# Experts stage: result places carried with the rows, per-tile scatter and 128-row biases, with a reordered last batch of masked attention

**Trace summary.** The page is one execution under the profiler, slowest core; times in us unless marked ns, Lnnn a source line. Parts: engine busy times, 40 slices in busy tenths (PEclk is TensorE's granted clock), DMA queues, the critical chain, the costliest instruction groups (busy, mean ns, idle before and its releaser), DMA issues. The chain is left out here.

```text
span 1840.9 us, 31104 instructions
## 1 busy us (share of the span) xinstructions
PE 1630.5 (89%) x13037; PEld 1251.2 (68%) x13037; DVE 953.4 (52%) x1635; ACT 655.3 (36%) x970; POOL 259.2 (14%) x174
## 2 busy tenths in 40 slices
PE   6997868999747999999999999999977999995877
PEld 3455645666546887878787888878765777772555
DVE  3235555766443555556554646465446835524555
ACT  2223333665322343525253334434244222221232
POOL 0003113000130000000000000000002433323741
PEclk9998978999868999999999999999987999996788
DMA  9952064878342120303021221213003221215400
GB/s 347 374 172 92 13 248 172 312 284 290 113 156 72 37 73 19 91 1 91 19 73 37 55 55 44 66 28 86 2 2 126 81 95 67 70 36 167 146 14 24
DMA packets 91356, 195.49 MB, mean 106 GB/s; under 512 B 11201, under 2 KB 46657, under 8 KB 82898
## 3 DMA queue, kind: packets, MB, share of 16 engines
q1 hardware_dynamic: 87538, 181.45, 30.3%
q0 software_dynamic: 3680, 12.06, 2.0%
HBM read 182.47 MB, written 11.01 MB: 105 GB/s over the span
## 5 line engine op out<-in xcount | busy, mean ns | idle before, releaser
L1745 PE MATMUL cross_ps_r<-cross_T_hi,kv_wk_hi 128*128 128x400 f32 (+1 forms) x512 | 185.3, 362 | 16.3 <-ACT cross_keys L1556 10.6
L1639 DVE CUSTOM_DVE_ANT_0 cross_pr<-cross_ps_s,cross_mask 128x400 f32<-128x400 f32 (+2 forms) x256 | 134.6, 570 | 91.8 <-PE cross_ps_s L1765 91.4
L1745 PE MATMUL cross_ps_r<-cross_T_lo,kv_wk_hi 128*128 128x400 f32 (+1 forms) x512 | 178.0, 348 | 0.0
L1745 PE MATMUL cross_ps_r<-cross_T_hi,kv_wk_lo 128*128 128x400 f32 (+1 forms) x512 | 177.6, 347 | 0.0
L1754 PE MATMUL cross_ps_r<-kv_wv_hi,cross_T_hi 128*128 128x512 f32 (+1 forms) x416 | 170.0, 409 | 0.0
L1754 PE MATMUL cross_ps_r<-kv_wv_lo,cross_T_hi 128*128 128x512 f32 (+1 forms) x416 | 163.9, 394 | 0.0
L1556 ACT ACTIVATE cross_keys<-cross_ps_r,cross_bk 128x400 f32<-128x400 f32 (+1 forms) x128 | 76.1, 596 | 246.4 <-PE cross_ps_r L1745 246.4
L1754 PE MATMUL cross_ps_r<-kv_wv_hi,cross_T_lo 128*128 128x512 f32 (+1 forms) x416 | 163.7, 393 | 0.0
L1575 ACT ACTIVATE cross_pT<-cross_ps_r 128x512 f32<-128x512 f32 (+1 forms) x192 | 92.3, 514 | 159.3 <-PE cross_ps_r L1777 158.6
L1629 DVE TENSOR_TENSOR cross_vals<-cross_ps_r,cross_bv 128x512 f32<-128x512 f32 (+1 forms) x104 | 71.6, 689 | 144.1 <-PE cross_ps_r L1754 141.5
L1777 PE MATMUL cross_ps_r<-all_ident,cross_pr 128*128 128x128 f32 (+1 forms) x832 | 120.3, 283 | 14.7 <-DVE cross_pr L1655 9.2
(11 more groups left out here) (326 smaller groups left out, 3164.8 us busy)
## 6 DMA issues: line engine op xcount, KB each, us to landing
moe_raw<-in_w SPq DMA_DIRECT2D x48, 1024.0 KB, 6.3
ctx_raw_T<-in_ctxT SPq DMA_DIRECT2D x24, 1024.0 KB, 14.1
kv_raw_T<-in_ctxT SPq DMA_DIRECT2D x48, 400.0 KB
ctx_rows_first<-in_ctxN SPq DMA_DIRECT2D x8, 1024.0 KB, 9.7
att_raw_v<-in_a_wv SPq DMA_DIRECT2D x8, 1024.0 KB, 5.9
att_raw_o<-in_a_wo SPq DMA_DIRECT2D x16, 512.0 KB, 4.5
kv_raw_T<-in_ctxT SPq DMA_DIRECT2D x16, 402.0 KB
cross_mask<-in_mask SPq DMA_DIRECT2D x16, 400.2 KB, 4.9
```

Of the source, the lines that this page charges most:

```text
L1639: dve.tensor_tensor_reduce(pr[:, h, cols], ps_s[:, h, 0:CHV[c]], neg[:, cols], 1.0, LOW, ALU.add, ALU.max, cmax[:, h, c:c + 1]).then_inc(m ...
L1745: mm = pe.matmul(ps_r[:, at, 0:CHW[c]], w, t, start=(k == 0 and n == 0), stop=(k == KT - 1 and n == 2))
```

**Starting point.**

| | before |
|---|---|
| median of 3 runs | 1842.01 us (1841.67 to 1845.07) |
| the profiled execution | 1842.62 us, span 1840.9 us |
| mean granted TensorE clock | 0.936 of full speed |
| TensorE busy | 1630.5 us (89%) |
| VectorE busy | 953.4 us (52%) |
| ScalarE busy | 655.3 us (36%) |
| GpSimd busy | 259.2 us (14%) |

**Task.**

```python
# layer 0, experts (8 experts, 2 for each of the 512 tokens, and one shared expert)
scores = softmax(xt @ gate_w.T)
top_vals, top_idx = top_k(scores, 2)
combine = sum(one_hot(top_idx, 8) * top_vals[..., None], axis=1)
for W1, B1, W2, B2, W3, B3, c in experts:
    h = silu(xt @ W1 + B1) * (xt @ W3 + B3)
    y += c[:, None] * (h @ W2 + B2)
z = (silu(xt @ sw1 + sb1) * (xt @ sw3 + sb3)) @ sw2 + sb2
x = x + y + z

# layer 1, masked attention to the context, 16 heads of 32
logits = einsum('bhqd,bhkd->bhqk', q, k) / sqrt(32) + (1 - mask) * -1e9
attn = softmax(logits) * group_prob
out = einsum('bhqk,bhkd->bhqd', attn, v) @ wo + wo_b
```

**Modification.** In the experts stage a row in the slots becomes 528 numbers wide: its normalized values, and in column 512 the place to which its result belongs, numbered 1 to 1024 by token and choice. For every tile of slots GpSimd reads that column, turns an empty slot's 0 into a spare place, and writes the results straight to their places with one indirect store; at the end SyncE and ScalarE each fetch four tiles with plain loads. The store of a tile is issued behind the load of the tile two ahead. The zeros go to the slots during the normalization ahead of the first self-attention. `bias` and `picks` have 128 rows where they had 64, and `picks` is a ring of 8 sets. The router's steps stand earlier on VectorE, the slots are given ahead of unit 1, and the first hidden product is taken before the shared expert's third matrix is split.

In masked attention the last batch has an order of its own: value rows 8 to 12 come on TensorE after the scores of the second group, and the copies of that group's transposes are shared by ScalarE and VectorE.

```diff
+ROW = D + 16
...
-        to_slots = nc.dram_tensor(f"{stage}_to_slots", ((NR + MORE) * P, D), F32).ap()
-        of_slots = nc.dram_tensor(f"{stage}_of_slots", ((NR + MORE) * P, D), F32).ap()
-        RAW, XS = 4, 2
+        results = nc.dram_tensor(f"{stage}_results", (1 + 2 * TOK + (NR + MORE) * P, D), F32).ap()
+        RAW, XS, PICKS = 4, 2, 8
         raw = [m.sb(f"raw{i}", [P, KT, D]) for i in range(RAW)]
         w_hi = [m.sb(f"w_hi{i}", [P, 2, KT, D], F32R) for i in range(3)]
         w_lo = [m.sb(f"w_lo{i}", [P, 2, KT, D], F32R) for i in range(3)]
-        bias = m.sb("bias", [S, 3, D], F32R)
-        picks = m.sb("picks", [S, SETS, P], F32R)
-        pick = m.sb("pick", [S, SETS])
-        b_sb, b2_sb = m.sb("b", [P, 2, NE, KT]), m.sb("b2", [NE, D])
+        bias = m.sb("bias", [P, 3, D], F32R)
+        picks = m.sb("picks", [P, PICKS, P], F32R)
+        pick = m.sb("pick", [P, SETS])
...
-        xs = m.sb("xs", [P, XS, D])
+        xs = m.sb("xs", [P, XS, ROW])
+        spare, goes_f, goes = m.sb("spare", [P, NR + MORE]), m.sb("goes_f", [P, 2, NR + MORE]), m.sb("goes", [P, NR + MORE], I32)
...
+        def load_results(eng, c):
+            for s in range(2):
+                eng.wait_ge(y_stored[s], 16 * ((NR + MORE + 1 - s) // 2))
+            for t in range(NT):
+                at = 1 + c * TOK + t * P
+                eng.dma_start(raw[c][:, t, :], results[at:at + P, :]).then_inc(gathered[t], 16)
...
-            sp.wait_ge(constant, 1)
-            every = to_slots.rearrange("(j p) d -> p j d", p=P)
-            sp.dma_start(every, zeros.unsqueeze(1).to_broadcast([P, NR + MORE, D])).then_inc(zeroed, 16)
-            for n in range(RAW, len(mats)):
+            for n in range(3, len(mats)):
                 load(sp, n)
+            sp.wait_ge(w_ready, len(mats))
+            load_results(sp, 0)
...
+            def find_places(u):
+
+                n = u - SHARED
+                pool.wait_ge(xs_loaded[n % XS], 16 * (n // XS + 1))
+                to = xs[:, n % XS, D:D + 1]
+                pool.tensor_scalar(goes_f[:, 0, n:n + 1], to, 0.0, spare[:, n:n + 1], ALU.is_equal, ALU.mult).then_inc(goes_ready, 1)
+                pool.wait_ge(goes_ready, 3 * n + 1)
+                pool.tensor_tensor(goes_f[:, 1, n:n + 1], goes_f[:, 0, n:n + 1], to, ALU.add).then_inc(goes_ready, 1)
+                pool.wait_ge(goes_ready, 3 * n + 2)
+                pool.tensor_copy(goes[:, n:n + 1], goes_f[:, 1, n:n + 1]).then_inc(goes_ready, 1)
+
             def store_rows(u):
                 n = u - SHARED
+                pool.wait_ge(goes_ready, 3 * n + 3)
                 pool.wait_ge(y_ready, n + 1)
-                pool.dma_start(of_slots[n * P:n * P + P, :], ys[:, n % 2, :]).then_inc(y_stored[n % 2], 16)
+                pool.indirect_dma_start(results[:, :], bass.IndirectOffsetOnAxis(goes[:, n:n + 1], 0),
+                                        ys[:, n % 2, :], None).then_inc(y_stored[n % 2], 16)
+
+            def spread_pick(w):
+                if w >= PICKS:
+                    pool.wait_ge(down_done, SHARED + w - PICKS)
+                pool.tensor_copy(picks[:, w % PICKS, :], pick[:, w:w + 1].to_broadcast([P, P])).then_inc(picks_ready, 1)
 
             pool.wait_ge(pick_ready, 1)
-            for w in range(SETS):
-                if w == NR + 1:
-                    pool.wait_ge(pick_ready, 2)
-                pool.tensor_copy(picks[:, w, :], pick[:, w:w + 1].to_broadcast([S, P])).then_inc(picks_ready, 1)
-                if w == NR:
-                    pool.wait_ge(slots_ready, 1)
-                    pool.wait_ge(zeroed, 16)
-                    for t in range(NT):
-                        for c in range(2):
-                            pool.indirect_dma_start(to_slots[:, :], bass.IndirectOffsetOnAxis(slot_i[:, c, t:t + 1], 0),
-                                                    xn[:, t, :], None).then_inc(scattered, 16)
+            for w in range(2):
+                spread_pick(w)
+            pool.wait_ge(zeroed, 16)
+            for t in range(NT):
+                pool.tensor_copy(rows[:, 1, t, 0:D], rows[:, 0, t, 0:D]).then_inc(rows_copied, 1)
+            for w in range(2, PICKS):
+                spread_pick(w)
+            pool.wait_ge(numbered, 2 * NT)
+            pool.wait_ge(rows_copied, NT)
+            pool.wait_ge(slots_ready, 1)
+            for t in range(NT):
+                for c in range(2):
+                    pool.indirect_dma_start(to_slots[:, :], bass.IndirectOffsetOnAxis(slot_i[:, c, t:t + 1], 0),
+                                            rows[:, c, t, :], None).then_inc(scattered, 16)
             pool.wait_ge(scattered, 16 * 2 * NT)
+            pool.wait_ge(spared, NR + MORE)
             for u in range(SHARED, SHARED + XS):
                 load_rows(u)
             for u in range(SHARED, UNITS):
+                find_places(u)
                 if u + XS < UNITS:
+                    pool.wait_ge(goes_ready, 3 * (u - SHARED) + 2)
                     load_rows(u + XS)
-                store_rows(u)
-            for s in range(2):
-                pool.wait_ge(y_stored[s], 16 * ((NR + MORE + 1 - s) // 2))
-            pool.wait_ge(w_ready, len(mats))
-            for t in range(NT):
-                for c in range(2):
-                    pool.indirect_dma_start(raw[c][:, t, :], None, of_slots[:, :],
-                                            bass.IndirectOffsetOnAxis(slot_i[:, c, t:t + 1], 0)).then_inc(gathered[t], 16)
+                if u > SHARED:
+                    store_rows(u - 1)
+                w = u - SHARED + 5
+                if w == PICKS:
+                    pool.wait_ge(pick_ready, 2)
+                if PICKS <= w < SETS:
+                    spread_pick(w)
+            store_rows(UNITS - 1)
...
+            dve.wait_ge(constant, 4)
+            step(dve.tensor_reduce(place[:, :], earlier[:, :], AX_X, ALU.add))
+            step(dve.tensor_scalar(place[:, :], place[:, :], -1.0, float(P - 1), ALU.mult, ALU.add))
+            for c in range(2):
+                for t in range(NT):
+                    dve.tensor_scalar(rows[:, c, t, D:D + 1], place[:, :], float(1 + c * TOK + t * P), None, ALU.add).then_inc(numbered, 1)
+            choose()
...
-            choose()
             choose_two()
+            hidden(0)
+            hidden_low(0)
             low(dve, 0, 2)
-            for u in range(UNITS):
+            give_slots()
+            for n in range(NR + MORE):
+                dve.tensor_scalar(spare[:, n:n + 1], place[:, :], float(1 + 2 * TOK + DH + n * P), None, ALU.add).then_inc(spared, 1)
+            for u in range(1, UNITS):
...
-                return pe.matmul(ps, picks[:, w, :], bias[:, i, :], start=False, stop=True)
+                return pe.matmul(ps, picks[:, w % PICKS, :], bias[:, i, :], start=False, stop=True)
...
+            for h in range(HG):
+                exp(LAST, 0, h)
+                key(LAST, 1, h)
+            for i in range(4, 8):
+                key(LAST, 1, i)
+                if i >= 6:
+                    shares(LAST, 0, 2 * i - 12, 2 * i - 10)
+            shares(LAST, 0, 4, 16)
+            for h in range(HG):
+                exp(LAST, 1, h)
+            outputs(LAST, 0)
+            shares(LAST, 1, 0, 16)
+            outputs(LAST, 1)
...
+            for h in range(HG):
+                share(LAST, 0, h)
+            for c in range(4):
+                shares(LAST, 4 * c, 4 * c + 4)
+                mask_scores(LAST, 1, c)
+            maxima(LAST, 1)
+            for h in range(HG):
+                values(LAST, 8 + h)
+                share(LAST, 1, h)
+            values(LAST, 12)
+            shares(LAST, 0, 16, 1)
...
-                if last:
-                    turn(b, 1, 0, 8)
-                    multiply(b, 1, 0)
-                    turn(b, 1, 8, 12)
-                    multiply(b, 1, 1)
-                    turn(b, 1, 12, 16)
-                    multiply(b, 1, 2)
-                    multiply(b, 1, 3)
-                else:
-                    for i in range(8):
-                        key(b + 1, 0, i)
-                        if i >= 6:
-                            turn(b, 1, 2 * i - 12, 2 * i - 10)
+                for i in range(8):
+                    key(b + 1, 0, i)
+                    if i >= 6:
+                        turn(b, 1, 2 * i - 12, 2 * i - 10)
+            for j in range(8):
+                rows_and_scores(LAST, j)
+            for i in range(8):
+                key(LAST, 1, i)
+                if i >= 6:
+                    turn(LAST, 0, 2 * i - 12, 2 * i - 10)
+            scores(LAST, 1, 0)
+            turn(LAST, 0, 4, 8)
+            multiply(LAST, 0, 0)
+            scores(LAST, 1, 1)
+            turn(LAST, 0, 8, 12)
+            multiply(LAST, 0, 1)
+            scores(LAST, 1, 2)
+            turn(LAST, 0, 12, 16)
+            scores(LAST, 1, 3)
+            for j in range(8, NJ):
+                values(LAST, j)
+            multiply(LAST, 0, 2)
```

(132 more changed lines are left out.)

55 lines of the change are left out of this document (25 added, 30 removed).

**Predicted.** TensorE was taken to bound both stretches, so its waiting or spaced-out time counts. The terms 6 + 8 + 12 + 4 + 9 - 2 = 37 us gave 1805 us, with 1793 to 1821 as the range.

**Outcome.** Change in run time: -3.0%.

The changed kernel takes 1789.74 us (1783.44 to 1791.73), the kernel before in the same comparison 1843.11 us: ratio 0.970, 95% interval 0.9678 to 0.9723, or 53.4 us less. The forecast was 1805 us. The first row is none of the change's doing: four other kernels with the old code took 144.7 to 146.8 us for it.

What follows compares the result with a forecast made beforehand.

Steps and rivals of the forecast that it cites:

- the waits for rows: Experts stage, ten later tiles: loads issued ahead of stores should take away about 8 of TensorE's 10.4 us of waiting.
- the last batch of masked attention: Value rows filling the 6.51 us idle stretch and two engines copying the last transposes should together save 9 us.
- The bias matmuls: Experts stage: 128 rows remove about 0.29 us at each of 57; 12 of 16.5 us counted, weight loads or splits may pace.
- The scatter: Experts stage, first tile: giving the slots ahead of unit 1 should move the scatter some 6 us forward.
- The end of the experts: VectorE idles 13.71 us for the gathered rows there; plain loads on two queues should save 4 us.
- the shared copies: Masked attention, last batch: two engines instead of one copy the last transposes; 9 us together with the value rows.
- The costs: Wider zero fill beside the first attention and extra small steps of VectorE and GpSimd: 2 us lost.
- The rival: GpSimd's indirect stores and place steps delay 15 tiles' row loads by 3 us each, last batch loses: 1850 us; slower 0.03.

**Why the prediction missed on the low side.**

The change was forecast to save 37 us and to end at 1805 us, no lower than 1793 us. It took 1789.74 us, 53.4 us less than before. The direction and the places were right. Two terms of the sum were mis-sized in the same way: the waits for rows, taken at 8 us, brought 14.0, and the last batch of masked attention, taken at 9 us, brought 14.2. Both were priced by the time in which TensorE idles, and neither counted that its work behind an idle stretch runs at a lower granted clock.

**The main cause of the outcome** is the faster round of the experts' fifteen tiles of slots: the stretch from the first tile's transposes to the last one's fell from 170.7 to 142.0 us, 28.7 of the 59.2 us by which the profiled executions differ. Two parts of the change make it, one behind the other: the new order of loads and stores takes the stretch from 170.7 to 156.0 us, and with that order in place the 128-row bias matmuls take it from 155.5 to 142.0 us. Before, the load of a tile's rows was issued behind the store of an earlier tile's result, and that result was in turn computed behind the transposes of an earlier loaded tile, which closed a loop. With the order alone turned round, in the kernel before, the kernel took 1827.82 us, 14.0 us less. With the order alone turned back, in the changed kernel, it took 1911.43 us, 121.7 us more, since the indirect store, a spread of a bias set and the place steps now stood in the loop, 4.63 us from store to load and not 0.53. Of the 122.7 us by which that stretch of fifteen tiles grew, 93 were idle time of TensorE and 30 its own work at a granted clock of 0.77 and not 0.99.

**The waits for rows.** The prediction took 8 of the 10.4 us of waits as the gain of the new order. The step that failed is to price a loop by part of the idle time that it leaves on TensorE. Turning the order alone brought 14.0 us. The fourteen intervals between the transposes of the fifteen tiles went from 170.7 to 156.0 us: 10.7 us of idle time were gone, all that stood there, and 4.0 us more came from TensorE's own work, busy for 156.0 and not 160.0 us at a granted clock of 0.99 and not 0.97. In a round with a wait of 3.28 us the mean clock was 0.89 and the matmuls took 12.62 us; in the round ahead of it, at 1.00, the same number took 11.06.

**The bias matmuls.** 12 us were forecast for widening them from 64 to 128 rows, from a spacing of 0.29 us at 57 of them (0.32 + 0.43 us against twice 0.23; with the 0.22 that the prediction names it would be 0.31). In the changed kernel the size is about right: with 64-row bias matmuls put back the kernel took 12.8 us more. But the prediction gave a reason that the runs don't bear out, that weight loads and splits would hold some units back: over the fifteen tiles TensorE was busy for 141.9 of 142.0 us. The missing part lies in the four shared units: behind them TensorE waited 4.5 us for the first scattered rows with wide bias matmuls and not at all with narrow ones. So the size came out close partly by luck. And the term does not stand by itself: widened alone, in the kernel before, they brought nothing that can be told (1839.53 against 1843.71 us, ratio 0.9992, 0.9975 to 1.0008), as the waits for rows rose from 10.4 to 23.0 us. The saving depends on the loop being open. The Trainium skill, "TensorEngine Tiling (Array Packing)", section "Tiling Modes", says that going from one tiling mode to another, and not just to another tile, drains TensorE. The traces agree as far as they can show it: a 64-row matmul among 128-row ones costs 0.29 to 0.32 us of spacing, and made 128 rows high it costs none.

**The scatter.** Giving the slots ahead of unit 1 was to bring 6 us. The stretch from the router's first product to the first tile's transposes shrank by 8.8 us; it took 57.9 to 59.3 us in five kernels with the old scatter and 48.9 to 51.5 in three with the new one. The scatter's first write went out at 274.4 us instead of 282.3, 7.9 us sooner, and the wait of TensorE for the first tile's rows went from 8.9 to 4.5 us. The shares of the earlier slots, of the other steps moved on VectorE and of the zero fill, which no longer moves its 3840 KB at that time, are open, as none of them was tried alone.

**The end of the experts.** Plain loads on two queues instead of eight indirect reads were to bring 4 us. They brought 4.4 by the trace, from the last expert product to the first query product; that stretch took 33.8 to 34.5 us in five kernels with the indirect reads and 29.4 to 30.4 in three with plain loads. They were not tried alone.

**The last batch of masked attention.** 9 us were forecast; with only this batch reordered the kernel took 14.2 us less, so this term was mis-sized by 5 us. The sum counted the idle stretch of 6.51 us and the shared copies. It left out the clock. In the last 24 us of the stage before, TensorE was busy for 14.49 us and the granted clock was 0.72 on average; from 1360 to 1370 us, at the end of the idle stretch and behind it, it was 0.50 of full speed, the lower of its two levels (1.2 against 2.4 GHz). Twenty transposes took 4.53 us there, thirty-two take 4.01 us now. The sum also gave weight to the shared copies, and without them the gain was still 14.1 us; by the trace 1 to 3 us may be theirs. The value rows do most of the work.

**The costs.** 2 us were set aside. The zero fill seems to cost more by itself: the stretch of the first self-attention took 96.9 to 98.3 us in five kernels without it there and 101.4 to 102.4 us in three with it, 4.5 us on average. The fill was not tried alone. ScalarE's list of waits in the changed kernel, from 145 to 246 us, shows where:

```profile
ACT att_qk_hi L495 <- DMA att_raw_qk<-in_a_wqk: 8.1, 2, 7.7
```

In a kernel without the fill there this wait is not on the list. The fill moves 3960 KB ahead of the second group's weights on the same queue, with the DMA engines at about 400 GB/s in all.

**The rival.** The strongest way to a slower kernel was named as indirect stores and place steps that delay each tile's load by 3 us, 45 us in all, beside a loss in the last batch. The delay is real, 4.1 us from store to load, and in the old order it cost 121.7 us. The change escapes it because the store ahead of a load is now that of a result one tile further back, which is ready sooner. The prediction had the new order in its sum but did not hold it against this rival. Its figure of 1850 us also takes off all 37 us, the 9 of the last batch among them, which the rival itself denies.

Added up, the terms as measured are 14.0 + 12.8 + 8.8 + 4.4 + 14.2 - 4.5 = 49.7 us. This mixes differences of medians (14.0, 12.8, 14.2) with stretches of single traces. The 3.7 us that are left to 53.4 can't be assigned; the changed kernel's own executions spread over 8.3 us.

**What to carry to other kernels.**

Before pricing waits one by one, look for a loop across engines: here store, load, transposes, product, copy, next store. While it is closed, savings of TensorE outside it can turn into waiting: the wider bias matmuls alone brought nothing, and 13.5 us over the fifteen tiles once the loop was open. A buffer's refill should be issued ahead of stores that hang on later results, most of all when the stores become dearer. And in this kernel the stretches in which TensorE idled cost their idle time and slower matmuls behind them: 10.7 and 4.0 us over the fifteen tiles, 93 and 30 us with the old order and the indirect store together. Work that fills such a hole is worth more than the hole is long.

**What was not expected of the hardware.**

A 64-row matmul between 128-row ones costs 0.29 us of spacing, and two thirds of that come behind it: its follower starts 0.43 us later, while it starts 0.32 us behind its forerunner.

Issuing an indirect store of 128 rows kept GpSimd for 1.99 us in the units, where a plain store of the same rows kept it for 0.54 us, and the last indirect store of the stage took 0.97 us, with VectorE idle. The first place step, on a single column, took 0.31 us as a rule and once 2.06 us beside a split of VectorE. That the two engines hinder each other is only argued from this, not shown. The Trainium skill, "DMA: Bandwidth & Descriptors", section "Anatomy of one DMA — SWDGE (gpsimd) path", gives about 2.0 us plus the bytes at 436 GB/s for one transfer issued by GpSimd, which by estimate would be 2.6 us for 256 KB. This case agrees for the plain stores before (2.6 us to landing, median from 340 to 470 us) and lies above it for the row loads: 3.3 us before, with the DMA engines busy 0.82 of the time, and 6.7 us after, with them busy 0.97 of the time, mostly on weight loads.
